# Attention maxima computed on one 64-row tile of TensorE each, issued between the score matmuls

## The diff under test

A unit's two matmuls read only the 48 rows of their own row tile, in both operands. The queries' operand keeps one copy (both row tiles side by side), so nothing in it has to be zero, and the zeroing by ScalarE and GpSimd and the waits for it are gone. In each step TensorE is given unit half, score matmul, unit half, score matmul, weighing; both score matmuls of a step are on one row tile (for two successive key tiles), and the unit is on the other. Weighing follows two steps later instead of three. Two early stages of the feed-forward layer are placed at other steps.

```diff
-PV_LAG = 3
-SLOTS = PV_LAG + 1
-OUTPUTS_AT = PV_LAG - 1
-TURN_AT = OUTPUTS_AT + 1
+PV_LAG = 2
+SLOTS = 2 * PV_LAG
+OUTPUTS_AT = PV_LAG
+TURN_AT = OUTPUTS_AT
...
-    x, c = u % ROW_TILES, u // ROW_TILES
+    x, c = (u + LEAD) % ROW_TILES, u // ROW_TILES
...
-def step_order(k):
-
-    return ((k + 1) % ROW_TILES, k % ROW_TILES)
+def tick_items(k):
+
+    return [(k // 2 * 2 + h, 1 - k % 2) for h in range(2)]
+
+
+def item_of(k, x):
+
+    return 2 * (k // 2 * 2 + 1 - x) + k % 2
...
-            for piece in unfilled[1]:
-                pool.memset(piece, 0.0).then_inc(S.zeroed_late, 1)
...
-            for piece in unfilled[0]:
-                act.activation(piece, zero[:].broadcast_to(piece.shape), ACT.Copy).then_inc(S.zeroed, 1)
...
-                last = pe.matmul(banks[:, S1_BANKS[n % 2] + half, :], q6[:, x, g * TILE_HEADS + j, first:first + P],
-                                 k6[:, g, half * BANK:(half + 1) * BANK], start=True, stop=True)
+                rows = slice(x * TILE_ROWS, x * TILE_ROWS + PART_ROWS)
+                last = pe.matmul(banks[:, S1_BANKS[n % 2] + half, :], q6[rows, g * TILE_HEADS + j, first:first + P],
+                                 k6[rows, g, half * BANK:(half + 1) * BANK], start=True, stop=True)
...
-                pe.wait_ge(S.exp, 2 * (k + 1))
+                pe.wait_ge(S.exp, item_of(k, 0) + 1)
...
-                late = weighed is not None and weighed % TB == 0
-                if weighed is not None and not late:
-                    weigh(weighed)
-                if unit is not None:
-                    unit_half(unit, 0)
-                    unit_half(unit, 1)
-                if 0 <= k < STEPS:
-
-                    for x in step_order(k):
-                        scores(k, x)
-                if late:
+                items = tick_items(k) if 0 <= k < STEPS else [None, None]
+                for half in range(2):
+                    if unit is not None:
+                        unit_half(unit, half)
+                    if items[half] is not None:
+                        scores(*items[half])
+                if weighed is not None:
                     weigh(weighed)
...
-                STEPS - 1: "copy_xq_t 1, silu 0"}
+                STEPS - 1: "copy_xq_t 1",
+                STEPS + 2: "silu 0"}
...
-                STEPS + 3: "dequantise_u 0"}
+                STEPS + 2: "dequantise_u 0"}
...
-        M.q6 = sb("q6", [P, ROW_TILES, KV_HEADS * TILE_HEADS, OWN], F16)
+        M.q6 = sb("q6", [P, KV_HEADS * TILE_HEADS, OWN], F16)
```

More of the change, by code:

```diff
@@ L131, in score_uses @@
         if k < STEPS:
-            for x in step_order(k):
-                at[("item", k, x)] = len(uses)
-                uses.append(("item", 2 * k + step_order(k).index(x)))
+            for kt, x in tick_items(k):
+                at[("item", kt, x)] = len(uses)
+                uses.append(("item", item_of(kt, x)))
         s = outputs_at(k, TURN_AT)
@@ L159, in attention_semaphores @@
     S.one = sem("ones_set")
-    S.zero = sem("zero_set")
     S.ident = sem("identity_ready")
@@ L188, in attention_semaphores @@
     S.part_st = [sem(f"qk_parts_stored{i}") for i in range(2 + QM)]
-    S.zeroed = sem("first_operands_zeroed")
-    S.zeroed_late = sem("other_operands_zeroed")
     S.ones = sem("max_scale_set")
@@ L280, in core_programs @@
         ones = sb("ones", [P, P])
-        zero = sb("zero", [P, 1])
         h = [M.h[:, t, :] if t < OT else M.attn[:, t - OT, :] for t in range(TB)]
@@ L340, in quantised @@
             return (M.w1q, M.w2q)[w][:].rearrange("p c n -> p (c n)")[:, c * W_COLS:(c + 1) * W_COLS]
[L344 to L348, removed]
         tensor_stages, scalar_stages, vector_stages, pool_stages = ffn
@@ L400, in load_queries @@
                         heads = slice(m * GROUPS * TILE_HEADS, (m + 1) * GROUPS * TILE_HEADS)
-                        sp.dma_start(q6[row:row + HD, x, heads], src).then_inc(S.q_load[m], 16)
+                        sp.dma_start(q6[row:row + HD, heads], src).then_inc(S.q_load[m], 16)
             def place_max(s):
@@ L412, in place_max @@
                     src = A.max_dram[s % 2, x * n:(x + 1) * n].rearrange("(r j a) b i -> r j (a b i)", r=MAX_ROWS, a=HT)
-                    sp.dma_start(q6[row:row + MAX_ROWS, x, g * TILE_HEADS:(g + 1) * TILE_HEADS,
+                    sp.dma_start(q6[row:row + MAX_ROWS, g * TILE_HEADS:(g + 1) * TILE_HEADS,
                                     half * HQ:(half + 1) * HQ], src).then_inc(S.max_ld[s % 2], 16)
-            sp.wait_ge(S.zeroed, len(unfilled[0]))
             sp.wait_ge(S.ones, 1)
@@ L423, in _ @@
             store_parts(2)
-            sp.wait_ge(S.zeroed_late, len(unfilled[1]))
             load_other_keys()
@@ L544, in clamp @@
                 return dve.tensor_scalar(out, ids, 0.0, float(VOCAB - 1), ALU.max, ALU.min)
-            dve.memset(zero[:], 0.0).then_inc(S.zero, 1)
             dve.memset(ones[:], 1.0).then_inc(S.one, 1)
@@ L628, in _ @@
                 low_part(i)
-            dve.wait_ge(S.zeroed, len(unfilled[0]))
             dve.wait_ge(S.k_sel, 1)
@@ L704, in _ @@
         def _(act):
-            act.wait_ge(S.zero, 1)
-            for piece in unfilled[0]:
-                act.activation(piece, zero[:].broadcast_to(piece.shape), ACT.Copy).then_inc(S.zeroed, 1)
             upper = slice(N_TRAIN, P)
@@ L758, in _ @@
             high_part(2)
-            act.wait_ge(S.zeroed, len(unfilled[0]))
             act.wait_ge(S.k_sel, 1)
@@ L768, in exponentials @@
             def exponentials(k, x):
-                item = 2 * k + step_order(k).index(x)
+                item = item_of(k, x)
                 if k >= SLOTS:
@@ L787, in _ @@
                 if k < STEPS:
-                    for x in step_order(k):
-                        exponentials(k, x)
+                    for kt, x in tick_items(k):
+                        exponentials(kt, x)
                 if k == min(EARLY_SCALAR):
@@ L969, in scores @@
                 pe.matmul(score_bank(use), k6[rows, g, kt * P:(kt + 1) * P],
-                          q6[rows, x, g * TILE_HEADS:(g + 1) * TILE_HEADS, half * HQ:(half + 1) * HQ],
+                          q6[rows, g * TILE_HEADS:(g + 1) * TILE_HEADS, half * HQ:(half + 1) * HQ],
                           start=True, stop=True).then_inc(S.s2, 1)
@@ L1527, in lm_tower @@
         M.k6 = sb("k6", [P, KV_HEADS, SEQ], F16)
-        M.q6 = sb("q6", [P, ROW_TILES, KV_HEADS * TILE_HEADS, OWN], F16)
-        M.fo = M.q6[:, 0].rearrange("p n t -> p (n t)").bitcast(F32)[:, 0:OT * D].rearrange("p (t n) -> p t n", t=OT)
+        M.q6 = sb("q6", [P, KV_HEADS * TILE_HEADS, OWN], F16)
+        M.fo = M.q6[:, 0:OT * 2].rearrange("p n t -> p (n t)").bitcast(F32).rearrange("p (t n) -> p t n", t=OT)
         M.start = sb("start", [P, SEQ + 2 * D], BF16)
-        late_junk = M.q6[:, 1].rearrange("p n t -> p (n t)").bitcast(BF16).rearrange("p (t n) -> p t n", t=OT)
-        M.junk = [sb("junk", [P, INNER], BF16), M.start[:, 0:INNER]] + [late_junk[:, t, :] for t in range(2, OT)]
+        late_junk = M.q6[:, OT * 2:].rearrange("p n t -> p (n t)").bitcast(BF16).rearrange("p (t n) -> p t n", t=OT // 2)
+        M.junk = [sb("junk", [P, INNER], BF16), M.start[:, 0:INNER]] + [late_junk[:, t, :] for t in range(OT // 2)]
         core_programs(nc, attention_semaphores(nc, ctx), F, M, A, feed_forward(nc, ctx, F, M))
```

## The program it belongs to

```python
h = W_eff[x]                                   # W_eff = W with delta added at token_indices
q, k, v = heads(layernorm(h) @ Wq), heads(layernorm(h) @ Wk), heads(layernorm(h) @ Wv)
attn = softmax(einsum('bhqd,bhkd->bhqk', q, k) * 16 ** -0.5)
h = h + merge(einsum('bhqk,bhkd->bhqd', attn, v)) @ Wo
y = bitlinear158(layernorm(h), w1, b1)         # activations to 8 bits, weights to -1, 0, 1
y = layer_norm(gelu(silu(y)), ln_g, ln_b)
return h + bitlinear158(y, w2, b2)
```

## Baseline

| what | value |
|---|---|
| time, median of 3 runs | 391.24 us (389.71 to 393.09) |
| the profiled execution's span | 387.4 us (slowest core; the others 379.9 to 386.8) |
| TensorE busy | 327.6 us, 85% |
| VectorE busy | 278.6 us, 72% |
| ScalarE busy | 241.0 us, 62% |
| unit maxima, L640 VectorE | 128 x 1218 ns |
| exponentials, L773 ScalarE | 256 x 604 ns |
| unit matmuls, L945 | 256, 80.3 us |
| weighing, L983 | 1024, 83.4 us |
| score matmuls, L969 | 256, 63.6 us; from 71.2 to 298.0 us |
| chain that ended last, by engine | PE 56%, DVE 14%, DMA 11%, issue 8% |
| chain, at the sums of the two weights | issue 3.82 us at 148.10 us and 7.25 us at 258.12 us |

### One profiled run, no edit

One profiled execution on the slowest core, in us unless ns is written; L12 is line 12 of the kernel. 1 busy time (PEld: TensorE's weight loads), 2 busy tenths in 40 slices (PEclk: granted clock), 3 DMA queues, 4 the chain that ended last, 5 costly groups with the idle time before them and its releaser, 6 DMA issues.

```text
span 387.4 us, 5812 instructions; the slowest of 8 cores (379.9 to 387.4 us)
## 1 busy us (share of the span) xinstructions
PE 327.6 (85%) x2116; PEld 131.0 (34%) x2123; DVE 278.6 (72%) x394; ACT 241.0 (62%) x427; POOL 120.8 (31%) x158
## 2 busy tenths in 40 slices
PE   4799779947999997899999999996697894668675
PEld 3297227411222221122222222222232442253543
DVE  4562477753788887788888888885467576879991
ACT  5455101534778885788797788875346894739442
POOL 6659100300000002313310000015534078918860
PEclk9989898985999999899999999998589996869889
DMA  5902782693000000312333113310000000000001
GB/s 96 286 28 69 133 106 71 149 305 93 2 1 3 4 0 4 110 56 64 104 109 105 50 69 111 109 29 4 0 1 0 2 0 2 0 0 12 16 29 54
DMA packets 13176, 23.09 MB, mean 60 GB/s; under 512 B 3708, under 2 KB 8028, under 8 KB 12764
## 3 DMA queue, kind: packets, MB, share of 16 engines
q0 software_dynamic: 3728, 14.94, 12.7%
q1 hardware_dynamic: 9420, 7.77, 9.2%
HBM read 19.89 MB, written 2.75 MB: 58 GB/s over the span
## 4 chain that ended last, share of the span: by engine, by line
PE 56%; DVE 14%; DMA 11%; issue 8%; POOL 6%; ACT 3%; SPq 1%; DVEq 0%; POOLq 0%; ACTq 0%
PE banks L945 15%; PE banks L983 14%; PE banks L969 11%; DMA max_dram<-max_turned 4%; PE banks L1209 3%; DMA k<-k_dram 3%; DMA h<-in_W,idx 2%; PE banks L874 2%; PE banks L1465 2%; PE banks L846 2%; PE banks L1473 2%; PE banks L1193 2%; DVE unit_max L640 2%; DVE f_ymx L1393 1%; DVE w2q L684 1%
## 5 line engine op out<-in xcount | busy, mean ns | idle before, releaser
L640 DVE TENSOR_REDUCE unit_max<-banks 128x1 f32<-128x1024 f32 x128 | 154.4, 1218 | 46.9 <-PE banks L945 46.7
L773 ACT ACTIVATE probs<-banks 128x512 f32<-128x512 f32 x256 | 134.7, 604 | 54.7 <-PE banks L969 54.4
L945 PE MATMUL banks<-k,q 128*128 128x512 f16 x256 | 80.3, 396 | 6.9 <-issue 2.9
L983 PE MATMUL banks<-probs,v 128*32 128x256 f32 x1024 | 83.4, 400 | 0.0
L969 PE MATMUL banks<-q,k 50*128 50x512 f16 x256 | 63.6, 396 | 18.6 <-DMA q<-max_dram 7.2
L969 PEld LDWEIGHTS banks<-q,k 50*128 50x128 f16 x256 | 16.4, 93 | 83.0 <-issue 37.1
L945 PEld LDWEIGHTS banks<-k,q 128*128 128x128 f16 x256 | 16.0, 98 | 59.6 <-issue 53.5
L983 PEld LDWEIGHTS banks<-probs,v 128*32 128x32 f32 x1024 | 20.7, 109 | 29.4 <-issue 21.8
L516 POOL TENSOR_SCALAR work<-work,w_scale 128x1024 f32<-128x1024 f32 x16 | 20.2, 1274 | 14.5 <-issue 14.4
L511 POOL PARTITION_ALL_REDUCE abs_tot<-abs_sum x2 | 0.8, 402 | 72.2 <-ACT junk L806 64.4
L1465 PE MATMUL banks<-ident,work 128*128 128x128 f32 x64 | 12.5, 377 | 7.3 <-DVE work L1401 7.3
(11 more groups left out here) (171 smaller groups left out, 429.0 us busy)
## 6 DMA issues: line engine op xcount, KB each, us to landing
work<-in_w1t POOLq DMA_DIRECT2D x8, 512.0 KB, 10.4
work<-in_w2t POOLq DMA_DIRECT2D x8, 512.0 KB, 3.7
q<-q_dram SPq DMA_DIRECT2D x24, 64.0 KB, 2.3
k<-k_dram SPq DMA_DIRECT2D x6, 224.0 KB, 7.5
work<-in_wq SPq DMA_DIRECT2D x1, 1024.0 KB
q_dram<-w2q SPq DMA_DIRECT2D x4, 256.0 KB, 2.7
wo_sb<-in_wo POOLq DMA_DIRECT2D x1, 1024.0 KB, 7.4
b_sb<-in_b POOLq DMA_DIRECT2D x1, 1024.0 KB, 6.4
```

What stands on the lines that cost most here:

```text
L640: dve.tensor_reduce(unit_max[:, s % 2, c:c + 1], banks[:, bank:bank + 2, :], AXY, ALU.max).then_inc(S.s1_read, 1)
L773: act.activation(probs[:, k % SLOTS, x], score_bank(use_at["item", k, x]), ACT.Exp).then_inc(S.exp, 1)
L945: last = pe.matmul(banks[:, S1_BANKS[n % 2] + half, :], q6[:, x, g * TILE_HEADS + j, first:first + P], k6[:, g, half * BANK:(half + 1) * B ...
L983: last = pe.matmul(banks[j * VW:(j + 1) * VW, PV_BANK, 0:HQ], v[:, kt, g, :], probs[:, k % SLOTS, x, jt, :], start=(kt == 0), stop=(kt == ...
```

## Forecast, written ahead of the run

The prediction took TensorE to bound the attention loop, with VectorE setting the pace after the change. Its terms, -12.5 + 1 - 0.5 = -12 us, gave 379 us, range 372 to 387 us with 8 chances in 10.

## On the chip

The kernel now needs 2.3% more time.

The changed kernel takes 399.83 us (median of 4 runs, 397.43 to 401.60) against 390.48 us (389.05 to 393.09) for the kernel before on the same chip: 1.0233 times, 95% interval 1.0157 to 1.0308. It is slower; whether by more than 2% the interval leaves open.

The account below looks back on a forecast made before the run.

Parts of the forecast that it names:

- the first eight steps: Start of the attention loop: these steps only lengthen the maxima's 13.96 us wait for their store, so they give no gain.
- its one rival for a slower end: Attention loop: unit and score matmuls do not overlap, a step costs 1.65 us, kernel 399 us; slower by over 1%: 0.05.
- The zeroing at the start: Zeroing of the queries' operand, removed by the change: said to lie off the chain; given no term in the sum.
- The gain in the loop: Attention loop: overlapped pairs make a step 1.21 us; eight steps go from 12.64 to 11.6 us, 1.0 us less.
- 12.5 segments: Attention loop from 89 us to 257 us: about 12.5 segments of eight steps remain to gain, 12.5 us in all.
- The sum: Whole kernel: -12.5 for the loop, +1 for the weights' sums waits, -0.5 for the drain, giving -12 us.
- The two waits for the weights' sums: Waits of 3.82 and 7.25 us of issue: latency, each growing by about half a microsecond.
- The drain: End of the attention loop: a step shorter, perhaps 0.5 us less.

## Review

### Why the prediction was wrong

**The main cause: TensorE's clock in the lead.** Before the first score matmul, 15 units of 2 matmuls run with no score matmul beside them, in turn with float32 projection matmuls. With 48 rows in place of 128 for these units, TensorE fell to 1.2 GHz (granted clock 0.50) between 40 and 50 us on seven of the eight cores and stayed there until past 80 us, though it was busy 10.00 of 10 us. The first score matmul on the slowest core came at 90.5 us instead of 71.2 us. With all 128 rows read by these 30 matmuls, and nothing else altered, the kernel took 381.66 us in place of 398.85 us: 17.2 us for the number of rows alone. The one core that kept its clock in the changed kernel took 370.9 us.

**The clock fell in the lead before, too, but came back.** In the kernel before, every core spent 3 to 4 us at half clock at least once between 42 and 63 us, during or just behind a wait of TensorE. The slowest fell twice, around waits of 2.46 and 2.88 us, and stood at 0.83, 0.88 and 0.95 in the three rows from 40 to 70 us. With full rows a unit's two matmuls took 1.01 us behind a wait of 4.48 us and 0.59 us again 5 us later. In the changed kernel the fall came behind a first wait as well (1.58 us on the slowest core), and the clock came back only at the lead's end, between 85 and 94 us, around the longest runs of projection matmuls there (16 of them in 3.78 us). Why narrow units hold it down isn't settled. They use less of the array, but they also cost time at every change between a narrow and a full matmul: at full clock a turn of the lead took 1.60 us with 48 rows and 1.29 us with 128. No run separates the two.

**The step that failed.** The prediction took all up to 89 us as unchanged: it said that the first eight steps only lengthen the wait for the store of the maxima, and counted gains from there. It gave the lead no term, and never asked what the clock would do. The lead cost 19.3 us on the slowest core. The zero halves that the change removed looked like waste; reading them let the clock come back. Its range of 372 to 387 us held no case of this kind, and its one rival for a slower end, that unit and score matmuls would not overlap (399 us), gives nearly the measured time by a mechanism that did not happen: they start together, 0.22 us from pair to pair. That the number fits is luck. Its price was low as well: in the new order with full-row units, where they can't overlap, a step at full clock took 1.85 us and not the rival's 1.65 us.

**The zeroing at the start** was rightly put off the chain: with it put back, and 48 rows kept, the kernel took 398.85 us against 399.83 us for the change.

**The gain in the loop** was right in its mechanism, but two sizes were off, and they nearly cancel. The step was forecast at 1.21 us unhindered and took 1.10 us; eight steps were forecast at 11.6 us and took 11.07 us, against 12.64 us before, so an undisturbed segment gained 1.57 us and not 1.0 us. Over the forecast's 12.5 segments that would be 19.6 us; the loop gave 10.3 us. Much of the rest was lost in one stretch: the four segments from 156.6 to 214.4 us took 57.8 us in place of 4 x 11.07 = 44.3 us, partly at 1.2 GHz (granted clock 0.54 from 180 to 190 us, where the kernel before had 1.00). That the overlap earns the gain, and not the order, is seen at equal clock: at half clock 1.98 us a step with it and 3.20 us with full-row units in the same order, at full clock 1.10 us and 1.85 us. The sum was -12 us; with the lead's rows full the kernel took 381.66 us on one chip and 379.53 us on another, 9.5 and 12.5 us under the kernel before on the same chips. That is about the forecast 379 us once the lead is mended, in part by luck, since terms of the sum were off both ways.

**The waits that were to stay** did: the store of the second segment's maxima took 14.45 us against 13.96 us. The two waits for the weights' sums, forecast to grow by about half a microsecond each, went from 3.82 to 2.90 us and from 7.25 to 7.35 us.

**The drain** was given -0.5 us and went the other way. The change also moved the first silu behind ScalarE's last output copy, which put a load of ScalarE's function table of 1.28 us and 2.00 us of silu on the chain. From the last score matmul to GpSimd's first square-root step after gelu it was 14.3 us before and 17.2 us after (298.0 to 312.27 us, 307.0 to 324.25 us), so 3.0 us more; from that step to the end the two are alike (75.1 and 75.2 us). The prediction knew the edit and gave it no term. Putting the silu back shortened this stretch by 2.6 us in the trace (17.3 to 14.7 us); in the times, 379.53 us both ways, that can't be seen.

**The sum of what happened**, slowest core to slowest core: +19.3 us in the lead, -10.3 us in the loop, +3.0 us behind it, 12.0 us in all, which is 399.4 - 387.4 us.

**What TensorE did while the clock fell.** The Trainium skill, page "TensorE: Matmul & The Clock Gate", section "What's actually happening", says that a block "sets K/N based on how busy the PE has been recently" (K of every N clock pulses reach TensorE). Here the busy share of the profile doesn't carry that: 10.00 of 10 us busy at granted clock 0.50 from 60 to 70 us after, 10.00 of 10 us at 0.95 before, and the measurement decides. What differed between the kernels of 398.85 and 381.66 us was only how many rows 30 matmuls read. The same page, in "Part 3: Packing small matmuls — row/col tiling", says that with fewer than 128 rows "most of the 128×128 array sits idle" and offers matmuls on several tiles at once; the trace agrees on the overlap, two matmuls on two row tiles with the same start at 131.57 us. Why one core in eight escaped the fall isn't settled.

### What to carry to other kernels

Before narrowing a TensorE operand, ask what else fills the array at that time. Beside a partner on the other row tile the narrow matmul earned 1.57 us in 12.64; alone, in turn with full-row matmuls in the lead, it kept the clock at half and cost 17 us, so there the full-row form, zeros and all, is worth keeping. And look at the granted clock of every stage, not only at busy time: an engine at half clock looks fully used.

### What the runs showed that was not expected

- At half clock TensorE can be busy without a gap and stay there: 40.00 of 40 us at 0.50 from 150 to 190 us in the kernel with the new order and full-row units, which took 556.94 us. Its lead kept a clock of 0.96 and 0.87; the fall came with a wait of 4.14 us for the load of the maxima. The kernel before fell around the same wait (granted clock 0.74 from 80 to 90 us, 0.75 from 90 to 100 us) and was at 1.00 from 100 us on. Here, where score matmuls of 50 rows ran alone instead of in pairs, it didn't come back.
- With the kernel before and only the unit matmuls cut to 48 rows, the lead fell to 0.50, and the loop too for a time (0.50 from 190 to 230 us); it took 455.66 us. In that order a matmul on one row tile often has no partner. Both cases have narrow matmuls without a partner between wider ones, as the lead has, but only the lead's 30 matmuls were tested by themselves.
- One program, one launch: at 370.9 us core 5 was 28.5 us faster than core 6 at 399.4 us; from 50 to 70 us their clocks were 1.00 and 0.50, and their first score matmuls started at 69.2 and 90.5 us.
